# A graph-attention and mixture-of-experts kernel: six full tiles before the last scatters, one block, and shorter reciprocal roots

## The chip, the cores and the metric

One core of a Trainium2 chip (trn2) runs the kernel. The metric is device time in microseconds (us) of that core, the median of the runs. One further execution was recorded by the profiler; its rows are what this document reads. The engines are TensorE (PE; its weight loads are PEld), VectorE (DVE), ScalarE (ACT), GpSimd (POOL) and SyncE (SP), which here only issues DMAs and keeps their order. TensorE's clock has two levels, 2.4 GHz (granted clock 1.00) and 1.2 GHz (0.50).

## The reference, cut to what matters

`x` is 128 graphs x 128 nodes x 128 features, so 16384 tokens; `adj` is one 128 x 128 adjacency for all graphs. There are 8 experts with a hidden width of 512, and each token goes to its 2 best.

```python
h = layernorm(x)
Wh = h @ W
e = leaky_relu((Wh @ a1)[:, :, None] + (Wh @ a2)[:, None, :], 0.2)
att = softmax(where(adj == 0, -inf, e))
x = x + att @ Wh

t = layernorm(x).reshape(16384, 128)
top_p, top_idx = top_k(softmax(t @ Wr + br), 2)
w = top_p / top_p.sum()
xn = layernorm(t)
y_e = gelu((xn * ln_g[e] + ln_b[e]) @ W1[e] + b1[e]) @ W2[e] + b2[e]
out = x + sum over the two chosen e of w_e * y_e
```

All of it is float32; the two products of the experts are made of three products of parts (a float32r high part and a low part of each operand).

## The kernel before, in words

**Graph stage.** The first block takes the graphs in 16 octets of 8. A loop written out over i = -3 to 18 (`iterations`, line 982) interleaves the steps of several octets on each engine: in iteration i TensorE does the ranks of octet i-3, the transposes and logits of i-2, the attention product of i-1 and the front of i+1 (`pe_iteration`, line 886). VectorE (`dve_iteration`, line 947) does the normalisation of i-2, the scores of i, the residual of i-1 with the placing of i-3, and then a second group: moments of i+3, roots of i+2 and i-1 (`dve_roots`, line 566), choice of experts of i-2. Within a group, `alternate` (line 494) takes one operation of each stream in turn, so that the dependent operations of one stream hide in the other's; a wait in one stream holds all of them, since the engine is in order. `Chain.follow` is a wait on the engine's own semaphore, one per dependent operation. The reciprocal root has a seed by an integer operation (line 605) and three Newton steps of three operations (lines 611 to 620).

**Routing.** Each token has a slot for its lower-numbered expert (level 0) and one for the other (level 1). The ranks (`pe_ranks`, line 389) give the slots; `dve_place` (line 711) keeps the running end of each expert's region in `base` and writes the slots into one of four `stage` buffers of an octet. GpSimd scatters the rows of an octet with eight indirect DMAs into `first_rows` in DRAM (`scatter_rows`, line 118), octet by octet.

**Low parts and biases.** The weights of the experts are split into a high part by ScalarE (`act_highs1`, `act_highs2`) and a low part by VectorE (`dve_lows1`, line 862, six in iteration 17 and two in iteration 18; `dve_lows2`). The biases are products of TensorE (`pe_bias`, line 817; experts 0 to 3 in iteration 15, 4 to 7 in iteration 16).

**Hand-over.** After iteration 18 `dve_plan` (line 736) works out the table: for each of 76 tiles of 512 rows (38 of level 0, 38 of level 1) the first row, the expert and whether it differs from the tile two before; `dve_plan_rest` (line 793) works out which rows lie beyond an expert's end. SP writes zeros behind each expert's rows (`zero_tail`, line 111), waits for the table and the low parts, and loads the first weights (lines 1017 to 1025). Then the block ends, with a barrier over the engines, and a second block begins; its buffers (`xs`, `xT`, `hf`, `hs`, ...) take the memory of the first. There SP first waits for all scatters (line 1323).

**Tile stage.** In step t (`step_of`, lines 1329 to 1406) TensorE does the first layer of tile t (`pe_layer1`, line 1138; four chunks of three products, two chunks, then the transposes `pe_x` of tile t+1, line 1129, then two more), the output transposes of t-2 (`pe_y`) and the second layer of t-1 (`pe_layer2`, line 1150). ScalarE copies x (`act_x`), does Gelu and half of the high parts; VectorE does the low part of x (`dve_x`, line 1196), the other high parts (line 1207), low parts (1215) and the output (`dve_y`, 1218 to 1227). GpSimd scatters the results (`pool_y`, line 1229): level 0 into `second_rows`, level 1 into `out`. SP (line 1329) in step t loads the rows of tile t+2 (`sp_x`), its w1 once the first layer of tile t is done, w2 of t+1 once the second layer of t-1 is done, and in steps 1 to 5 writes the zeros of level 1 (one, two, two, one, one). The first six steps are written out, the rest are loops of six.

Of the kernel before, what the change touches and what calls it, by code (L numbers as in the profile page):

```python
# [39 lines left out]
WHOLE = float(2 ** 23)  # L40
ROOT_SEED = float(0x5f375980)


def moe_kernel(nc, x, adj, gnn_w, gnn_a, wr, br, ln_g, ln_b, w1, b1, w2, b2, out):
# [14 lines left out]
    U = 6  # L59
    FAR = float(2 ** 22)  # L60
    assert N == P and D == P and G % OCT == 0 and H % P == 0 and ROWS % TILE == 0 and NO % TOKR == 0

# [14 lines left out]
    with ExitStack() as whole:  # L77
# [17 lines left out]
        stage = [keep(f"stage{r}", [P, OCT, RS]) for r in range(NS)]  # L95
# [29 lines left out]
        to_route = whole.enter_context(ExitStack())  # L125

        def keep_to_route(name, shape, dt=F32):
            return to_route.enter_context(nc.sbuf_tensor(name, shape, dt))

        tok = [keep_to_route(f"tok{n}", [P, OCT, D]) for n in range(TOKR)]  # L130
        tok_in = [whole.enter_context(nc.semaphore(f"tok_in{n}")) for n in range(TOKR)]
        tri = keep_to_route("tri", [P, P], BF16)
        ones = keep_to_route("ones", [P, P], BF16)
        gw = keep_to_route("gw", [P, D])
        a1rep = keep_to_route("a1rep", [P, P])
        a2rep = keep_to_route("a2rep", [P, P])
        mask = keep_to_route("mask", [P, P], BF16)
        identb = keep_to_route("identb", [P, P], BF16)
        wrs = keep_to_route("wrs", [P, E])
        brs = keep_to_route("brs", [P, E])  # L140
        ranked = keep_to_route("ranked", [P, E])
        region = keep_to_route("region", [P, 2, E])
        kth = keep_to_route("kth", [P, TOKENS // TILE])
        jth = keep_to_route("jth", [P, NT1])
        within = keep_to_route("within", [P, CH])
# [5 lines left out]
        vecs = keep_to_route("vecs", [NV, P])  # L151
        cols = keep_to_route("cols", [P, NV])
# [9 lines left out]
        with ExitStack() as ctx:  # L162
# [13 lines left out]
            exp_try = sb("exp_try", [P, 1])  # L176
            small_in = sem("small_in")
# [7 lines left out]
            xn = sb("xn", [P, OCT, D])  # L185
            xnT = sb("xnT", [P, OCT, P])
            wh = [sb(f"wh{r}", [P, OCT, D]) for r in range(2)]
            um = sb("um", [P, OCT, P])
            ex = sb("ex", [P, OCT, P])
            prT = sb("prT", [P, OCT, P])  # L190
            xhT = sb("xhT", [P, OCT, P])
# [30 lines left out]

            ps_t = [ps(f"ps_t{h}", [P, HALF, P]) for h in range(2)]
            ps_wh = ps("ps_wh", [P, HALF, D])
            ps_u = [ps(f"ps_u{h}", [P, HALF, P]) for h in range(2)]
            ps_h = [ps(f"ps_h{h}", [P, HALF, D]) for h in range(2)]
# [4 lines left out]
            b1_m = ps_wh[:].rearrange("p b d -> p (b d)")[:, 0:E * HC]  # L231
# [50 lines left out]
            KT = TOKENS // TILE  # L282
            count = sb("count", [P, 2, E])
            tiles = sb("tiles", [P, 2, E])
            ends = sb("ends", [P, 2, E])


            filled = um[:].rearrange("p b n -> p (b n)")[:, 0:2 * E * KT].rearrange("p (l k) -> p l k", k=KT)
            past = sb("past", [P, 2, NT1, E + 1])
            hits = sb("hits", [P, 2, NT1, E])  # L290
            who = sb("who", [P, 2, NT1])
            before = sb("before", [P, 2, NT1])
            rowf = sb("rowf", [P, 2, NT1])
            live = sb("live", [P, 2, NT1])
            have = sb("have", [P, 2, NT1])
            idle = sb("idle", [P, 1])
# [269 lines left out]
            def dve_roots(dve, one, two, r):  # L566
# [41 lines left out]
                src, dst = seed, root[r]  # L608
                for _ in range(3):
                    chain.follow()  # L610
                    chain.mark(nc.vector.tensor_tensor(tiny[:, m, :], src[:, m, :], src[:, m, :], ALU.mult))
                    yield True
                    chain.follow()
                    chain.mark(nc.vector.scalar_tensor_tensor(tiny[:, m, :], tiny[:, m, :], -0.5, var[:, m, :],
                                                              ALU.mult, ALU.mult))
                    yield True
                    chain.follow()
                    chain.mark(nc.vector.scalar_tensor_tensor(dst[:, m, :], tiny[:, m, :], 1.5, src[:, m, :],
                                                              ALU.add, ALU.mult))
                    yield True  # L620
                    src, dst = dst, src
# [113 lines left out]

            def dve_plan(dve):

                chain = Chain(dve, plan_step)

                def link(ins):  # L740
                    chain.mark(ins)
                    chain.follow()


# [684 lines left out]
```

## Time and profile before

| | us |
|---|---|
| median of 3 runs | 807.1 (804.4 to 807.83) |
| the profiled execution's own time | 807.98 |
| its span, first to last instruction | 805.9 |
| busy: TensorE / VectorE / ScalarE / GpSimd | 727.3 / 660.5 / 590.7 / 439.8 |
| mean granted clock of TensorE | 0.956 |

The busy time is a mean over stages that differ, so the profile is to be read by stage: the graph stage until about 260 us, the hand-over, and the tiles from about 288 us on. A line of a group says: engine, line, operation, written tile <- read tiles, shape, count, busy us and mean ns, and behind it how long the engine had been idle just before such instructions and what ended that. Matmuls are pipelined, so that TensorE's busy time is not time at its peak; a float32 product of two operands counts as two matmul instructions, a transpose as one.

### The profile page before, as it was taken

What the parts mean: (1) busy time and instruction counts of PE and PEld (TensorE: products, weight loads), DVE (VectorE), ACT (ScalarE), POOL (GpSimd) and SP (SyncE); (2) the same over time, 40 slices, a digit from 0 to 9 for tenths busy, and PEclk for the clock granted to TensorE, in tenths of its full rate; (3) what the DMA queues carried; (4) which work ended last, traced back from release to release, by engine and by line L of the source; (5) the groups of instructions that cost most, each with busy time, mean ns of one, the idle gap of its engine ahead of it and who ended that gap; (6) DMA issues with size and microseconds to landing.
All of it is one profiled execution on the core that took longest, in us unless ns stands there. A gap on an engine that the chain in (4) does not pass through costs nothing.

```text
span 805.9 us, 19442 instructions
## 1 busy us (share of the span) xinstructions
PE 727.3 (90%) x4177; PEld 608.2 (75%) x4177; DVE 660.5 (82%) x2487; ACT 590.7 (73%) x1269; POOL 439.8 (55%) x462
## 2 busy tenths in 40 slices
PE   4899999999997078999999999999999999999993
PEld 2777788888886056887888888778878888888882
DVE  6799999999989647787888888878887888887882
ACT  4999899999972056776777777767777777777771
POOL 0005546555557503565666566665665666666666
PEclk9999999999986569999999999999999999999997
DMA  9603325222222948675757657796675647455431
GB/s 255 204 28 107 119 94 166 101 76 87 74 87 88 321 147 240 197 239 171 266 159 240 239 193 256 244 313 196 209 251 158 200 140 245 118 173 161 119 96 38
DMA packets 98785, 137.29 MB, mean 170 GB/s; under 512 B 11350, under 2 KB 79504, under 8 KB 98721
## 3 DMA queue, kind: packets, MB, share of 16 engines
q1 hardware_dynamic: 78848, 93.57, 37.6%
q0 software_dynamic: 18304, 42.39, 14.9%
q10 hardware_dynamic: 1568, 0.63, 0.3%
q8 instruction: 22, 0.36, 0.2%
q14 instruction: 43, 0.34, 0.1%
HBM read 53.19 MB, written 55.57 MB: 135 GB/s over the span
## 4 chain that ended last, share of the span: by engine, by line
PE 55%; DVE 17%; issue 8%; DMA 6%; POOL 5%; SPq 4%; ACT 4%; ACTq 0%; DVEq 0%; POOLq 0%
PE ps_l L1146 20%; PE ps_l L1158 19%; PE ps_x L1135 3%; PE ps_y L1167 3%; POOL first_rows L120 3%; DVE stage L544 2%; DVE bn L553 2%; DMA xs<-first_rows 2%; DVE bn L561 2%; PE ps_h L385 2%; POOL out L1233 2%; PE ps_t L321 1%; DMA xs<-second_rows 1%; SPq L1263 1%; DMA second_rows<-xs 1%
## 5 line engine op out<-in xcount | busy, mean ns | idle before, releaser
L1146 PE MATMUL ps_l<-xT,w1c 128*128 128x512 f32 x912 | 246.6, 407 | 1.5 <-DVE xT L1200 1.5
L1158 PE MATMUL ps_l<-hs,w2c 128*128 128x512 f32 x912 | 229.4, 400 | 0.0
L1239 POOL DMA_INDIRECT second_rows<-xs x152 | 154.3, 1015 | 130.8 <-DVE xs L1225 93.5
L1215 DVE TENSOR_TENSOR hs<-hf,hs 128x512 fp32r<-128x512 f32 x304 | 211.0, 700 | 11.2 <-ACT hs L1187 2.8
L1180 ACT ACTIVATE hf<-ps_l,bias 128x512 f32<-128x512 f32 x304 | 195.3, 688 | 23.7 <-PE ps_l L1146 9.4
L120 POOL DMA_INDIRECT first_rows<-stage x128 | 126.6, 989 | 143.5 <-DVE stage L730 108.4
L1233 POOL DMA_INDIRECT out<-xs x152 | 154.5, 1017 | 89.1 <-DVE xs L1225 51.7
L1146 PEld LDWEIGHTS ps_l<-xT,w1c 128*128 128x128 f32 x912 | 168.4, 192 | 36.1 <-issue 2.1
L1158 PEld LDWEIGHTS ps_l<-hs,w2c 128*128 128x128 f32 x912 | 165.9, 188 | 32.8
L1207 DVE CAST hs<-hf 128x512 fp32r<-128x512 f32 x152 | 77.9, 512 | 80.3 <-ACT hf L1180 79.2
L1193 ACT ACTIVATE yT<-ps_l,bias 128x512 f32<-128x512 f32 x76 | 52.5, 690 | 101.5 <-PE ps_l L1158 101.5
L1187 ACT CAST hs<-hf 128x512 fp32r<-128x512 f32 x152 | 94.5, 622 | 4.8
L1225 DVE SCALAR_TENSOR_TENSOR xs<-ps_y,xs 128x128 f32<-128x128 f32 x304 | 84.8, 339 | 0.0
L1135 PE MATMUL ps_x<-ident,xs 128*128 128x128 f32 x304 | 47.1, 278 | 33.3 <-DMA xs<-first_rows 30.3
L1135 PEld LDWEIGHTS ps_x<-ident,xs 128*128 128x128 f32 x304 | 37.9, 143 | 45.9 <-DMA xs<-first_rows 32.9
L1200 DVE TENSOR_TENSOR xT<-ps_x,xT 128x512 fp32r<-128x512 f32 x76 | 51.9, 683 | 15.3 <-ACT xT L1174 15.3
L456 ACT ACTIVATE xn<-tok,shift,root 128x128 f32<-128x128 f32 x128 | 52.6, 493 | 5.3 <-DVE shift L626 5.3
L1174 ACT CAST xT<-ps_x 128x512 fp32r<-128x512 f32 x76 | 44.0, 579 | 9.4 <-PE ps_x L1135 9.3
L428 ACT ACTIVATE ex<-ex,nbig 128x128 f32<-128x128 f32 x128 | 50.3, 410 | 0.0
L1167 PEld LDWEIGHTS ps_y<-ident,yT 128*128 128x128 f32 x304 | 38.1, 142 | 12.9 <-ACT yT L1193 2.6
L1167 PE MATMUL ps_y<-ident,yT 128*128 128x128 f32 x304 | 46.0, 274 | 1.8 <-ACT yT L1193 1.8
L358 PEld LDWEIGHTS ps_u<-a1rep,xnT 128*128 128x128 f32 x256 | 34.6, 196 | 16.4 <-issue 16.4
(151 smaller groups left out, 962.3 us busy)
## 6 DMA issues: line engine op xcount, KB each, us to landing
xs<-first_rows SPq DMA_DIRECT2D x38, 520.0 KB, 4.1
xs<-second_rows SPq DMA_DIRECT2D x38, 516.0 KB, 3.8
w1c<-w1s SPq DMA_DIRECT2D x31, 512.0 KB
w2c<-w2s SPq DMA_DIRECT2D x31, 512.0 KB
tok<-in_x SPq DMA_DIRECT2D x15, 512.0 KB, 4.2
first_rows<-zeros SPq DMA_DIRECT2D x8, 520.0 KB, 5.3
second_rows<-zeros SPq DMA_DIRECT2D x8, 516.0 KB, 4.9
second_rows<-xs POOLq DMA_INDIRECT x152
```

The lines of the kernel that those rows point to most:

```text
L120: nc.gpsimd.indirect_dma_start(out=firsts_dram, out_offset=bass.IndirectOffsetOnAxis(ap=stage[r][:, b, SLOT1:SLOT1 + 1].bitcast(I32), axis=0),
L1135: last = nc.tensor.transpose(ps_x[:, c, :], xs[q][:, c, XH - 1:XH - 1 + D], ident[:])
L1146: last = nc.tensor.matmul(ps_l1[c][:], w1c[r][:, a, c * P:(c + 1) * P], xT[r][:, b, :], start=(n == 0), stop=(n == 2))
L1158: last = nc.tensor.matmul(ps_l2[:], w2c[r][:, a, c * D:(c + 1) * D], hs[r][:, b, c, :], start=(c == 0 and n == 0), stop=(c == HC - 1 and n ...
L1167: last = nc.tensor.transpose(ps_y[:, c, :], yT[:, c * P:(c + 1) * P], ident[:])
L1180: nc.scalar.activation(hf[c][:], ps_l1[c][:], ACT.Gelu, bias=biases[:, ds(column + c, 1)]).then_inc(gelu_ok, 1)
L1187: nc.scalar.copy(hs[q % 2][:, 0, c, :], hf[c][:]).then_inc(acthigh_ok, 1)
L1207: nc.vector.tensor_copy(hs[q % 2][:, 0, c, :], hf[c][:]).then_inc(high_ok, 1)
L1215: nc.vector.tensor_tensor(hs[q % 2][:, 1, c, :], hf[c][:], hs[q % 2][:, 0, c, :].bitcast(F32), ALU.subtract).then_inc(low_ok, 1)
L1225: last = nc.vector.scalar_tensor_tensor(held, ps_y[:, c, :], xs[q][:, c, weight:weight + 1], held, ALU.mult, ALU.add)
L1233: nc.gpsimd.indirect_dma_start(out=out_rows, out_offset=bass.IndirectOffsetOnAxis(ap=xs[q][:, c, ID - 1:ID].bitcast(I32), axis=0), in_=xs[ ...
L1239: nc.gpsimd.indirect_dma_start(out=seconds_dram, out_offset=bass.IndirectOffsetOnAxis(ap=xs[q][:, c, 0:1].bitcast(I32), axis=0), in_=xs[q] ...
```

## The change

Three things are changed. First, in the root: one step of third order (four operations, its scale left out and made good in the next step's constants) and one Newton step take the place of three Newton steps.

Second, the tiles 0 to 5 (`EARLY` = 6) are taken from rows that are full of tokens after the first 13 octets (`SEEN` = 13). `dve_early` runs as a third stream in the second group of iteration 15, `pe_early` turns its result into a table at the start of iteration 16 on TensorE, and `dve_early_table` writes it after the first group of iteration 16. The logits of octet 14 wait for that table, as the two share a PSUM bank. SP fetches the rows of tiles 0 to 3 when octets 0 to 12 have been scattered.

Third, the two blocks are one, without the barrier. The graph stage's buffers and the tile stage's are laid over each other by hand: `hf` and `xT` over the stages of octets 12 and 13, `xs` and the second w2 buffer over `tok`, `hs` behind them; explicit waits guard the first use of each. The ranks of octet 15 stand on TensorE between the halves of tile 0's first layer, all low parts of w1 and the biases in iteration 17 on VectorE, followed by the low part of x of tile 0 and then the choice of octet 15. The full plan is 27 steps, 14 after VectorE's tile 0 and the rest after tile 1; TensorE spreads its result (`pe_planned`) at the end of its step 2, and VectorE writes the table (`dve_planned`) at the end of its step 2. The zeros of level 0 are written by SP after the first loads and in step 0, and SP waits for the table, all scatters and these zeros in step 4, ahead of tile 6.

```diff
-                src, dst = seed, root[r]
-                for _ in range(3):
-                    chain.follow()
-                    chain.mark(nc.vector.tensor_tensor(tiny[:, m, :], src[:, m, :], src[:, m, :], ALU.mult))
...
+                chain.mark(nc.vector.tensor_tensor(tiny[:, m, :], seed[:, m, :], seed[:, m, :], ALU.mult))
...
+                chain.mark(nc.vector.tensor_tensor(tiny[:, m, :], tiny[:, m, :], var[:, m, :], ALU.mult))
...
+                chain.mark(nc.vector.scalar_tensor_tensor(tiny[:, m, :], tiny[:, m, :], -10.0 / 3.0, tiny[:, m, :],
+                                                          ALU.add, ALU.mult))
...
+                chain.mark(nc.vector.scalar_tensor_tensor(seed[:, m, :], tiny[:, m, :], 5.0, seed[:, m, :],
+                                                          ALU.add, ALU.mult))
...
+                    if h == 0 and j == SEEN + 1:
+                        pe.wait_ge(early_table_ok, 3)
...
+            def pe_early(pe):
+                pe.wait_ge(early_ok, 1)
+                pe.wait_ge(lg_read, SEEN + 1)
+                pe.wait_ge(rank_read, SEEN)
+                for c in range(2):
+                    last = nc.tensor.matmul(plan_m[:, c, 0:EARLY], early[:, c:c + 1].to_broadcast([P, P]),
+                                            ident[:, 0:EARLY], start=True, stop=True)
+                last.then_inc(early_ps, 1)
...
+            def dve_tables(dve, first, end, dead, done):
+                rows, experts = plan_m[0:1, 0, first:end], plan_m[0:1, 1, first:end]
+                nc.vector.tensor_scalar(table[:, 0, first:end], rows, dead, None, ALU.add).then_inc(done, 1)
+                nc.vector.tensor_copy(table[:, 1, first:end], experts).then_inc(done, 1)
+                nc.vector.tensor_scalar(table[:, 2, first:end], experts, float(HC + 1), None, ALU.mult).then_inc(done, 1)
+                new = max(first, 2)
+                dve.wait_ge(done, 2)
+                nc.vector.tensor_tensor(table[:, 3, new:end], table[:, 1, new:end], table[:, 1, new - 2:end - 2],
+                                        ALU.not_equal).then_inc(done, 1)
...
+            def dve_planned(dve):
+                dve.wait_ge(planned_ps, 1)
+                dve_tables(dve, EARLY, NT, float(NL * CAP), table_ok)
...
+                if i == NO + 1:
+                    dve_lows1(dve, range(E))
                     dve_bias(dve)
+                    dve_x(dve, 0, 0)
...
+                if isinstance(t, int) and t == 0:
+                    act.wait_ge(scattered[SEEN % NS], 16 * OCT * (SEEN // NS + 1))
...
+                    graphs_sp(sp)
+                    sp.wait_ge(early_table_ok, 4)
                     for r in range(NS):
+                        sp.wait_ge(scattered[r], 16 * OCT * ((SEEN - 1 - r) // NS + 1))
+                    sp.wait_ge(h_read, 2 * NO - 2)
+                    for t in range(AHEAD):
+                        sp_x(sp, t, t, 0, False)
+                    sp.wait_ge(low2, E)
...
+                    sp.wait_ge(low1, E)
+                    load_weights(sp, e, 0, w1c, w1all, 2 * H, w1_in)
...
+                        if isinstance(t, int) and t == EARLY - 2:
+                            sp.wait_ge(table_ok, 4)
+                            for r in range(NS):
+                                sp.wait_ge(scattered[r], 16 * OCT * (NO // NS))
+                            sp.wait_ge(tails_zero[0], 16 * (NL + 1))
...
+                        if isinstance(t, int) and t == 0:
+                            pe_ranks(pe, NO - 1)
...
+                        if isinstance(t, int) and t < 2:
+                            for _ in range(PLAN_STEPS[t]):
+                                next(plan, None)
+                        if isinstance(t, int) and t == 2:
+                            dve_planned(dve)
```

## Rows read from the trace of the kernel before

**Rows 1.** Windows: stretch, us, busy us of each engine, PEclk, DMA share, GB/s.

```profile
126.00:139.00 13.00, 12.48 (x103) 10.99 (x102) 12.72 (x88) 12.16 (x40) 7.62 (x9) 1.00 0.40 132
...
250.00:260.00 10.00, 5.84 (x27) 5.52 (x27) 8.98 (x31) 1.94 (x7) 7.63 (x8) 0.50 0.26 94
260.00:270.00 10.00, 0.99 (x11) 0.81 (x10) 9.05 (x31) 0.00 (x0) 7.88 (x9) 0.50 0.70 233
270.00:280.00 10.00, 0.00 (x0) 0.00 (x0) 5.76 (x18) 0.00 (x0) 4.23 (x5) 0.50 1.02 344
...
290.00:300.00 10.00, 10.00 (x41) 8.02 (x40) 7.21 (x13) 8.26 (x14) 0.00 (x0) 0.79 0.25 75
300.00:310.00 10.00, 10.00 (x51) 8.23 (x50) 7.51 (x17) 8.12 (x14) 1.94 (x2) 1.00 0.47 139
```

**Rows 2.** Waits from 254 to 290 us: total, times, longest.

```profile
PE ps_x L1135 <- DMA xs<-first_rows: 24.9, 1, 24.9
```

**Rows 3.** The chain of waits, three landings on it: start, us, what.

```profile
274.49 6.14 DMA first_rows<-stage
...
282.15 3.66 DMA xs<-first_rows
...
311.26 6.34 DMA xs<-first_rows
```

**Rows 4.** The timeline from 238 to 265 us, all engines.

```profile
241.77 1.95 PE L344 MATMUL ps_m<-wrs,xhT 128*128 128x8 f32 x16 [0.24 <-ACT xhT L410]
...
242.41 1.64 DVE L553 BATCH_NORM_STATS2 bn<-stage 128x6 f32<-128x128 f32 x8
...
244.19 0.22 DVE L661 TENSOR_TENSOR lg<-ps_m,ratio 128x64 f32<-128x64 f32 x1
...
251.33 4.08 DVE L866 SCALAR_TENSOR_TENSOR w1s<-w1s,cols 128x512 fp32r<-128x512 f32 x6
...
259.54 0.85 PE L397 MATMUL ps_m<-base,ident 128*128 128x144 f32 x2 [3.90 <-DVE hot L702]
...
260.30 0.69 PE L401 MATMUL ps_m<-hot,ones 128*128 128x128 bf16 x8
...
261.77 0.29 DVE L730 TENSOR_REDUCE stage<-chosen 128x16 int32<-128x128 f32 x1
...
264.73 0.99 POOL L120 DMA_INDIRECT first_rows<-stage  x1 [0.28 <-POOL stage L470]
```

**Rows 5.** The timeline: first and last operation that write the table.

```profile
271.31 0.34 DVE L783 TENSOR_SCALAR table<-before 1x76 int32<-1x76 f32 x1
...
271.95 0.27 DVE L789 TENSOR_TENSOR table<-who 1x74 int32<-1x74 f32 x1
```

**Rows 6.** The timeline: six products of the first layer, twice.

```profile
288.46 2.90 PE L1146 MATMUL ps_l<-xT,w1c 128*128 128x512 f32 x6 [1.49 <-DVE xT L1200]
...
296.15 1.65 PE L1146 MATMUL ps_l<-xT,w1c 128*128 128x512 f32 x6
```

**Rows 7.** The chain of waits in a middle octet: two root operations among others.

```profile
126.63 0.09 DVE tiny L611
...
126.88 0.10 DVE tiny L614
```

**Rows 8.** The timeline of the first pass: two root operations alone.

```profile
9.65 0.17 DVE L614 SCALAR_TENSOR_TENSOR tiny<-tiny,var 128x8 f32<-128x8 f32 x1
9.85 0.17 DVE L618 SCALAR_TENSOR_TENSOR root<-tiny,seed 128x8 f32<-128x8 f32 x1
```

**Rows 9.** The timeline: TensorE's wait for the rows of tile 5.

```profile
317.65 0.75 PE L1135 MATMUL ps_x<-ident,xs 128*128 128x128 f32 x4 [2.78 <-DMA xs<-first_rows]
```

**Rows 10.** Instructions on xs from 280 to 330 us: ns min/median/max; landings.

```profile
L1239 POOL DMA_INDIRECT second_rows<-xs x12: 982/986/1298, 307.8 to 327.7; - x12
...
DMA to landing us min/median/max: 3.7/4.9/6.2
```

**Rows 11.** Groups by line from 500 to 700 us: VectorE's copies of the high parts.

```profile
L1207 DVE CAST hs<-hf 128x512 fp32r<-128x512 f32 x60 | 31.1, 518 | 31.4 <-ACT hf L1180 31.3
```

More of the change, by code:

```diff
@@ L292, in moe_kernel @@
[L292 to L295, printed above, removed]
-            idle = sb("idle", [P, 1])
+            full = sb("full", [P, E])
+            sums0 = [sb(f"sums0_{n}", [P, HALF + E]) for n in range(3)]
+            ends0 = sb("ends0", [P, 1 + E])
+            past0 = sb("past0", [P, E])
+            before0 = sb("before0", [P, 1])
+            taken = sb("taken", [P, E])
@@ new lines, in moe_kernel @@
+            early = sb("early", [P, 2])
+            past = sb("past", [P, 2, 1 + E])
+            hits = sb("hits", [P, 2, E])
+            hits2 = sb("hits2", [P, 2, E])
+            who = sb("who", [P, 2])
+            before = sb("before", [P, 2])
+            rowf = sb("rowf", [P, 2])
+            live = sb("live", [P, 2])
+            have = sb("have", [P, 2])
+            offset = sb("offset", [P, 2])
+            planned = sb("planned", [P, 3, 2])
+            idle = sb("idle", [P, 1])
@@ new lines, in dve_plan @@
+                chain.follow()
+                yield step(nc.vector.tensor_tensor(ends[:], sums[2][:, :, HALF:], sums[2][:, :, 0:E], ALU.add))
+                chain.follow()
+                yield step(nc.vector.tensor_scalar(idle[:], ends[:, 1, E - 1:E], -1.0, float(NT1), ALU.mult, ALU.add))
+                chain.follow()
+                yield step(nc.vector.tensor_scalar(ends[:, 1, :], ends[:, 1, :], idle[:], None, ALU.add))
+                chain.follow()
+                yield step(nc.vector.tensor_tensor(tiles[:], ends[:], tiles[:], ALU.subtract))
@@ new lines, in dve_plan, with pe_planned @@
+                chain.follow()
+                yield step(nc.vector.tensor_tensor(planned[:, 2, :], have[:], live[:], ALU.mult))
+                nc.vector.tensor_tensor(planned[:, 0, :], rowf[:], live[:], ALU.mult).then_inc(planned_ok, 1)
+                chain.follow()
+                yield True
+            def pe_planned(pe):
+                pe.wait_ge(planned_ok, 1)
+                pe.wait_ge(rank_read, NO)
+                for c in range(3):
+                    for l, (first, end) in enumerate(((EARLY, NT1), (NT1, NT))):
+                        last = nc.tensor.matmul(plan_m[:, c, first:end], planned[:, c, l:l + 1].to_broadcast([P, P]),
+                                                ident[:, 0:end - first], start=True, stop=True)
+                last.then_inc(planned_ps, 1)
@@ L973, in dve_iteration @@
                 streams.append(dve_lows2(dve, LOWS2.get(i, ())))
+                if i == NO - 1:
+                    streams.append(dve_early(dve))
                 alternate(*streams)
@@ L1110, in moe_kernel @@
+            ps_x = graphs_of(3)
+            ps_l1 = [bank[n] for n in (4, 5, 6, 0)]
+            ps_l2 = bank[1]
+            ps_y = graphs_of(2)
             x_in = [sem(f"x_in{r}") for r in range(U)]
```

539 lines of the change are left out of this document (300 added, 239 removed).

## Prediction, made before the kernel was run

> **What bounds the kernel now.** I read the windows of each stage first, then the waits, then the chain of waits, then the timeline around the hand-over. The reader is to see a hole between two busy stages. In the graph stage VectorE works 12.72 of 13.00 us and TensorE 12.48, and from 290 us on TensorE works without a pause; between 260 and 280 us it has next to nothing, while DMA goes to its limit [rows 1]. TensorE waits 24.9 us there, until the first tile's rows have landed [rows 2]. Neither the last octet's mathematics nor the planning holds it: the slots of octet 15 are known at 262.06 us [rows 4], but GpSimd issues the scatters one behind another, the last landing at 280.63; only then may the first tile's 520 KB be fetched (282.15, plus 3.66 us) [rows 3]. The tiles' first product starts at 288.46 [rows 6]. From there the order is 76 tiles that TensorE paces, so the end moves about as that start moves, less what is put between tiles.
>
> **The sum.** The profiled execution took 807.98 us against a span of 805.9 and a median of 807.1; the sum is a difference made on that execution, set against the median.
>
> *The third Newton step.* Nine dependent small operations become seven per pass. Where the streams alternate, such an operation holds the chain for 0.09 to 0.10 us [rows 7], so a pass saves 0.19; about 12 passes lie in the part where VectorE is on the chain: 2.3 us. In the two start-up passes the operations stand alone, 0.20 apart [rows 8]: up to 0.8 more. TensorE has only 0.5 us of slack per octet [rows 1], and where it paces the stage the saving is nothing. Bounds 0 and 3.3; I take 2.0, nearer the upper end because the middle octets' chain goes through VectorE.
>
> *Early table.* The 15 small operations of dve_early alternate with the streams of iteration 15; at 0.1 to 0.2 us each they cost 1.5 to 3 us of VectorE, and VectorE sat idle 1.30 us just after, waiting for attention products, so about nothing is left on the path (bounds 0 and 1.7). pe_early is four passes of the kind of the logits, 1.95/16 = 0.12 us each [rows 4]: 0.5. **The new wait** is the one that costs: the logits of octet 14 now wait for the third operation of dve_early_table, since both use the same PSUM bank. That table follows the residual and the moments of octet 15, which end at 242.41 + 1.64 = 244.05 [rows 4]; plus 0.5 for pe_early and 0.65 for the tables (the same four operations took 0.91 us [rows 5]) gives 245.2. The logits started at 241.77 [rows 4]. Behind them on TensorE stand the bias products and ranks of octet 14; on VectorE the choice of octet 14 waits, and with it, because the streams alternate, the root of octet 15. So everything from the reading of the logits (244.19 [rows 4]) moves by 3.1 us.
>
> *Start of tile 0.* SP can fetch the rows of tiles 0 to 3 at about 246, when the table is there and octet 12 has landed; four transfers of 520 KB have 15 us, and a load lands in 3.7 to 6.2 us [rows 10]. They are hidden, and so is the first w2 load ahead of the w1 loads. Last comes w1: all eight low parts (eight times 4.08/6 = 0.68 us) now run from 251.33 + 3.1 = 254.4 to 259.8, then SP's wake-up 0.3 and a landing of about 4.1 (range 3.7 to 6.2 [rows 10]): 264.2. The x side is earlier: the logits of octet 15 end 3.1 later, at 258.7, then 1.1 us of transposes, 0.6 on ScalarE, 0.7 on VectorE: 261.1. With the 2.0 of the roots the first product starts at 262.2, against 288.46: **26.3 us earlier**. The Gelu table load (1.3 us) now follows the last exponential at about 264, beside the ranks.
>
> *Given back.* The ranks of octet 15 stand between the products of tile 0: from 259.54 to 260.99 [rows 4], 1.45 us. pe_planned is six small products, 0.7. The full plan's 27 steps stand behind tiles 0 and 1 on VectorE; chained ones are 0.20 apart [rows 8], free ones 0.1, some 2.6 and 2.1 us, where a tile leaves VectorE 2 x 31.4/60 = 1.05 us idle [rows 11] and the first two have no output work (1.3 us more). Then dve_planned waits for TensorE and adds 2 us ahead of tile 3. Of these I let 2.0 show as late xT of tiles 2 and 4; bounds 0 and 4.5. Against it stands the old pause of 2.78 us at tile 5 [rows 9], whose rows were asked for at 311.26, behind two writes of zeros, and took 6.34 us [rows 3]. Its order on SP is unchanged, so it comes again, but a TensorE made late by VectorE waits less: 1.2 us back. In all 1.45 + 0.7 + 2.0 - 1.2 = 3.0. The old planning chain itself (262 to 272) was hidden beside the scatters and brings nothing by going.
>
> 26.3 - 3.0 = **23.3 us**; 807.1 - 23.3 = 783.8, say **784**.
>
> *The gate behind the six tiles.* Tile 6 needs all scatters. Octet 15's slots now come after its ranks, which wait behind half of tile 0: 262.2 + 2.9 + 1.45 + 1.1 = 267.7. GpSimd, free at 264.73 before [rows 4], starts at 267.9; from there to the start of the eighth issue it took 274.49 - 264.73 = 9.8 us, and 6.14 to land [rows 3]: 283.8. SP comes to that wait after four tiles. Tile 0 has 2.9 + 1.45 + 1.1 + 2.9 = 8.3 us, the others 200/30 = 6.7 (two copies a tile, 60 in 200 us [rows 11]): 262.2 + 8.3 + 20 = 290.5. It is hidden with 6 us to spare. If the cover went, each microsecond past about 294 would be TensorE idle. GpSimd's issue takes 986 ns in the median beside tiles [rows 10], so VectorE's work does not visibly stretch it. The Trainium skill, "SBUF — State Buffer", section "SBUF: two separate sides", speaks against this part: it says a fp32 copy of VectorE within SBUF locks GpSimd out of the port it writes descriptors through, so an indirect DMA waits for the copy. By that rule each of the two copies per tile would hold one issue for its length; by the rows' copy of 518 ns [rows 11] that is an estimated 2 us on eight issues, still inside the 6, so the sum by either is the same and only the gate's margin shrinks; the issues' maximum of 1298 ns [rows 10] agrees in part.
>
> **The rivals.**
> *A, the early start is worth less: 791.* DMA carries in 25 us the early rows and weights (4 MB), three octets of scatters and zero writes; a w1 landing of 6.2 instead of 4.1 is 2.1, no gain from the roots 2.0, the plan's whole 4.5 on the path instead of 2.0 another 2.5: 784 + 6.6. For it: DMA is full at 270 to 280 [rows 1]. Against: at 250 to 260 its share is 0.26.
> *B, worth more: 778.* The pause at tile 5 goes with the slow stretch behind it (2.8, and 2.9 instead of 1.4 for six products), the plan hides fully (2.0): 784 - 1.6 - 1.5 - 2.0, with the roots at 3.3: 778. For it: VectorE's idle time per tile. Against: SP's order is the same.
> *C, the gate: 789.* Octet 15 lands 9 us or more later than I have it; tile 6 waits about 5. Against: the margin above. That would be the change not doing in full what it says, six tiles not covering the tail.
> *D, slower: 821.* After the hole, in which the granted clock is 0.50 (1.2 GHz) [rows 1], TensorE starts its tiles at that level: six products take 2.90 us at 288.46 and 1.65 at 296.15 [rows 6], when it is full again (2.4 GHz; 1.00 in 300 to 310 [rows 1]). The early tiles are cut by ranks, by late xT and by the plan; if these pauses kept the clock at 1.2 GHz through all six, a tile of 6.7 us would take twice that: six times 6.7 is 40, less about 3 that either kernel pays at its start, less 23 gained: 14 slower. It decides from (23 + 3)/6.7, about four tiles at low clock, on. For: the pause of 2.78 us [rows 9] did end in half clock. Against: with no pause in 300 to 310 it stayed full [rows 1]. The Trainium skill, "TensorE: Matmul & The Clock Gate", section "HAM oscillation", describes this case, a loop whose every round waits for a DMA and so starts every round slow; the trace agrees for the one long pause only.
>
> **The numbers.** Forecast 0.60, own range 779 to 789; A 0.18; B 0.15; C 0.04; D 0.03. A measurement of this kernel tells about 0.5% (4 us) from no change. A, B and C all stay on the fast side; faster 0.95, slower 0.03, and 0.02 for within 0.5%, a start delayed by both A and C with more. The range reaches past A and B, 774 to 796, for the unknown landing and clock.
>
> **What would show it.** Right: the first product of the tiles near 262; eight low parts in one row ending near 258; logits of octet 14 some 3 us later relative to the transposes ahead of them; seven root operations per pass and an octet period near 12.8 instead of 13.0; the ranks inside tile 0; no wait of TensorE for rows at tile 6; the last scatter of octet 15 landing before SP's turn at tile 4. Wrong: first product past 268 (A), a pause at tile 6 (C), a granted clock of 0.5 beyond tile 1 (D), or a period unchanged at 13.0 (roots worth nothing).

## The result, and the profile after it

The changed kernel takes 797.02 us (median of 4 runs, 794.88 to 798.82), the kernel before 807.47 in the same series; the ratio is 0.9873, 95% interval 0.9834 to 0.9913. It is 10.4 us faster, where 23.3 were forecast; 797.0 lies 1 us above the top of the stated range, 774 to 796. The profiled execution took 796.96 us against a span of 795.2:

```profile
span 795.2 us, 19442 instructions
...
PE 735.5 (92%) x4193; PEld 614.5 (77%) x4193; DVE 651.2 (82%) x2474; ACT 592.4 (74%) x1269; POOL 438.4 (55%) x461
```

The windows after, with the columns of [rows 1]:

```profile
240.00:250.00 10.00, 8.02 (x43) 7.56 (x43) 4.94 (x30) 2.40 (x4) 5.04 (x6) 0.50 0.33 97
250.00:260.00 10.00, 10.00 (x58) 9.69 (x59) 7.83 (x40) 3.02 (x8) 4.25 (x5) 0.56 0.82 278
260.00:270.00 10.00, 3.70 (x16) 2.98 (x16) 7.49 (x27) 2.96 (x6) 6.93 (x7) 0.61 0.65 244
270.00:280.00 10.00, 9.35 (x48) 7.58 (x48) 8.09 (x28) 8.06 (x13) 5.91 (x8) 0.88 0.67 221
280.00:290.00 10.00, 9.51 (x52) 7.74 (x51) 9.72 (x35) 5.65 (x9) 3.27 (x4) 1.00 0.85 281
290.00:300.00 10.00, 4.23 (x15) 3.16 (x14) 3.71 (x8) 3.27 (x5) 4.10 (x4) 0.66 0.75 234
```

The hole of [rows 1] is gone: from 270 to 290 us TensorE works 18.9 of 20 us. But there is a second hole, 5.8 us wide, from 290 to 300, and all of 240 to 250 passes at the low level of the clock. The timeline of TensorE, its last logits, the first products of three tiles and the two waits for rows:

```profile
245.32 3.55 PE L389 MATMUL ps_m<-wrs,xhT 128*128 128x8 f32 x16 [1.98 <-DVE table L854]
248.72 6.96 PE L952 MATMUL ps_wh<-cols,w1s 128*128 128x1 f32 x32
...
267.39 1.65 PE L1250 MATMUL ps_u<-xT,w1c 128*128 128x512 f32 x3 [6.30 <-DMA w1c<-w1s]
...
289.02 0.94 PE L1250 MATMUL ps_u<-xT,w1c 128*128 128x512 f32 x3
...
296.44 1.11 PE L1237 MATMUL ps_u<-ident,xs 128*128 128x128 f32 x4 [5.77 <-DMA xs<-first_rows]
297.20 1.63 PE L1250 MATMUL ps_h<-xT,w1c 128*128 128x512 f32 x3
...
303.07 0.86 PE L1250 MATMUL ps_u<-xT,w1c 128*128 128x512 f32 x3
...
313.83 1.11 PE L1237 MATMUL ps_u<-ident,xs 128*128 128x128 f32 x4 [2.66 <-DMA xs<-first_rows]
...
320.30 0.86 PE L1250 MATMUL ps_u<-xT,w1c 128*128 128x512 f32 x3
```

The tiles start at 267.39, 21.1 us before the 288.46 of [rows 6], and not the 26.3 forecast. Tile 6 starts at 320.30, 10.5 before (the timeline of before has it at 330.79), and that is the whole gain: the spans of the two executions (795.2 and 805.9) differ by no more, 10.7. So 10.6 us are given back in six tiles. The transposes of tile t+1 stand in the middle of tile t, so the wait at 296.44 is that for the rows of tile 4, within tile 3; from tile 3's first product (289.02) to tile 4's (303.07) are 14.05 us, against 6.47 before: 7.6 given back at one place. Tiles 0 to 3 (267.39 to 289.02) take 21.6 instead of 18.4, 3.2 more. The old pause [rows 9] comes one tile later, at tile 6, and costs what it did.

What the rows of tile 4 waited for is on SP's queue. The chain of waits, start, us, what, from the moment at which the first zero write may go; L116 and L117 are `zero_tail`, L1375 and L1376 the register loads ahead of a tile's weights, L1368 the fetch of tile 4's rows:

```profile
272.14 0.28 SPq L116
...
277.43 1.42 SPq L117
278.89 0.83 SPq L1375
...
281.20 0.88 SPq L116
...
285.70 0.92 SPq L1375
...
291.74 0.40 SPq L1368
```

Seven writes of zeros, with the register load that each needs, take 6.8 us (four, 272.1 to 278.9) and 4.5 us (three, 281.2 to 285.7); between and behind them stand the register loads and tests of three weight loads (6.5 us) and one zero write of level 1 (1.1). Only then, 19.6 us after the first write, SP asks for the rows of tile 4: 10.5 us after tile 2 has begun (281.23), where in the kernel before it was 2.4 us after. SP could not begin sooner: it had waited 6.4 us for the placing of octet 15, as only then the end of each expert's rows is known (`tails`).

```profile
SPq L116 <- DVE tails L862: 6.4, 1, 6.4
```

It is its last wait. From 272.14 until it asks for the rows of tile 6 at 307.49 its own work sets the time of each fetch. In before the level-0 writes ran from 263.2 to 273.8 us, beside the scatters, while TensorE waited anyway.

### The profile page after: what moved, and what is told of

Its sections match the earlier page's. It is cut to its first block, busy times and chain, and to the rows that moved or that the text cites. A ratio compares the mean times of both kernels' runs of the same rounds, so it can differ in the third digit from the quotient of the medians.

```text
span 795.2 us, 19442 instructions
## 1 busy us (share of the span) xinstructions
PE 735.5 (92%) x4193; PEld 614.5 (77%) x4193; DVE 651.2 (82%) x2474; ACT 592.4 (74%) x1269; POOL 438.4 (55%) x461
## 4 chain that ended last, share of the span: by engine, by line
PE 59%; DVE 18%; DMA 7%; issue 6%; SPq 4%; ACT 4%; POOL 2%; ACTq 0%; DVEq 0%; POOLq 0%
PE ps_t L1264 20%; PE ps_h L1250 10%; PE ps_t L1250 5%; PE ps_u L1250 5%; PE ps_u L1237 3%; PE ps_wh L1275 3%; DVE stage L589 3%; DVE bn L598 2%; DMA xs<-first_rows 2%; PE ps_h L430 2%; DVE bn L606 2%; PE ps_t L364 2%; DMA second_rows<-xs 2%; PE ps_wh L952 2%; DVE stage L706 1%
## 5 line engine op out<-in xcount | busy, mean ns | idle before, releaser
L1264 PE MATMUL ps_t<-hs,w2c 128*128 128x512 f32 x912 | 231.4, 402 | 0.0
L1264 PEld LDWEIGHTS ps_t<-hs,w2c 128*128 128x128 f32 x912 | 165.9, 188 | 34.4
L1250 PE MATMUL ps_h<-xT,w1c 128*128 128x512 f32 x456 | 138.8, 413 | 0.0
L1306 ACT ACTIVATE yT<-ps_t,bias 128x512 f32<-128x512 f32 x76 | 52.4, 689 | 104.2 <-PE ps_t L1264 104.2
L1293 ACT ACTIVATE hf<-ps_h,bias 128x512 f32<-128x512 f32 x152 | 104.8, 690 | 2.9 <-PE ps_h L1250 2.8
L1250 PEld LDWEIGHTS ps_h<-xT,w1c 128*128 128x128 f32 x456 | 81.4, 192 | 14.2
L1338 DVE SCALAR_TENSOR_TENSOR xs<-ps_wh,xs 128x128 f32<-128x128 f32 x304 | 84.8, 338 | 0.0
L1250 PE MATMUL ps_u<-xT,w1c 128*128 128x512 f32 x228 | 66.2, 399 | 7.4 <-DMA w1c<-w1s 6.3
L1250 PE MATMUL ps_t<-xT,w1c 128*128 128x512 f32 x228 | 66.5, 400 | 0.0
L1237 PE MATMUL ps_u<-ident,xs 128*128 128x128 f32 x304 | 47.5, 280 | 11.9 <-DMA xs<-first_rows 10.6
L1237 PEld LDWEIGHTS ps_u<-ident,xs 128*128 128x128 f32 x304 | 37.9, 144 | 24.8 <-DMA xs<-first_rows 13.6
L1293 ACT ACTIVATE hf<-ps_t,bias 128x512 f32<-128x512 f32 x76 | 52.5, 690 | 0.8 <-PE ps_t L1250 0.8
```

The costliest lines, as they stand in the source:

```text
L1237: last = nc.tensor.transpose(ps_x[:, c, :], xs[q][:, c, XH - 1:XH - 1 + D], ident[:])
L1250: last = nc.tensor.matmul(ps_l1[c][:], w1c[r][:, a, c * P:(c + 1) * P], xT[r][:, b, :], start=(n == 0), stop=(n == 2))
L1264: last = nc.tensor.matmul(ps_l2[:], w2c[r][:, a, c * D:(c + 1) * D], hs[r][:, b, c, :], start=(c == 0 and n == 0), stop=(c == HC - 1 and n ...
L1293: nc.scalar.activation(hf[c][:], ps_l1[c][:], ACT.Gelu, bias=biases[:, ds(column + c, 1)]).then_inc(gelu_ok, 1)
L1338: last = nc.vector.scalar_tensor_tensor(held, ps_y[:, c, :], xs[q][:, c, weight:weight + 1], held, ALU.mult, ALU.add)
```

## The experiments

The times of one series of runs are compared with the kernel before on the same chip: 807.36 us for e1 to e4, 806.56 for e5 to e8, 808.23 for e9 to e12.

**e1 and e2: more tiles fetched ahead.** The rows of tiles 4 and 5 (or 4 alone) are fetched together with those of tiles 0 to 3, in front of the zero writes.

```diff
-            AHEAD = 4
+            AHEAD = 6
```

> The changed kernel, with the rows of all six early tiles fetched ahead (AHEAD 6 instead of 4). Theory (SP's queue): the pause of 5.77 us of TensorE at tile 4 comes from SP, which reaches the fetch of tile 4 only at 291.7 us, behind seven writes of zeros at about 1.8 us each and its own waits; fetched ahead, the pause and the slow stretch behind it (about 1.4) go, and some of the one at tile 6: 797.0 - 7 to 9 = 788 to 790, with tile 0's first product still near 267. Rival (DMA is full, not SP): the fetch would be late wherever it stands; two more fetches ahead load the DMA earlier, w1 lands later, 796 to 799.

> Only tile 4 more is fetched ahead (AHEAD 5). Theory (SP's queue): the pause at tile 4 goes, but tile 5's fetch now stands where tile 5's stood in the kernel before the change, behind two writes of zeros, so a pause of 1 to 3 us comes at tile 5; 789 to 794, between the changed kernel and e1. Rival (DMA is full): no change, 796 to 799.

e1 took 791.15 us (ratio 0.9793, 0.9762 to 0.9824), e2 791.91 (0.9803, 0.9767 to 0.9839). The timeline of e1, TensorE and SP:

```profile
264.59 1.65 PE L1250 MATMUL ps_u<-xT,w1c 128*128 128x512 f32 x3 [4.22 <-DMA w1c<-w1s]
306.65 1.11 PE L1237 MATMUL ps_u<-ident,xs 128*128 128x128 f32 x4 [6.30 <-DMA xs<-first_rows]
...
287.38 13.02 SPq L117 DMA_DIRECT2D second_rows<-zeros  x5
301.67 0.40 SPq L1368 DMA_DIRECT2D xs<-first_rows  x1
```

The pause of 5.8 us leaves tile 4 and stands before the first tile that is fetched behind the zero writes: tile 5 in e2 (6.53 us, rows asked for at 296.55), tile 6 in e1 (6.30, asked for at 301.67). So it is not that tile's data, but the place of its fetch in SP's queue; that it is not the scatters either, for which SP would wait ahead of tile 6, e6 shows. Both kernels come out 3.5 to 4.4 us under e5 by the ratios, though the intervals still overlap. In their traces no second pause follows: the old one at tile 6 is swallowed by the moved one.

**e3 and e4: the roots alone.** e3 is the changed kernel with three Newton steps again, e4 the kernel before with the new roots, its only edit (shown, cut).

```diff
-                for _ in range(3):
...
+                chain.mark(nc.vector.scalar_tensor_tensor(tiny[:, m, :], tiny[:, m, :], -10.0 / 3.0, tiny[:, m, :],
+                                                          ALU.add, ALU.mult))
...
```

> The changed kernel with the three Newton steps back (nine operations instead of seven in each pass). Theory: the shorter root brought 1.0 us in the graph stage (the reading of the logits in iteration 15 moved from 231.34 to 230.33), so this is 0.5 to 2 slower than the changed kernel: 797.5 to 799. Rival (the forecast's term of 2.0, or 3.3 at most): 799 to 800.3. Rival (roots worth nothing): 796 to 797.5.

> The kernel before with the shorter root alone. Theory: its graph stage ends 1 us sooner, and since the scatters of the last octets are issued one behind another, octet 13 to 15, the hand-over follows only as far as the scatters start sooner: 0.5 to 1.5 us faster than the kernel before, 806 to 807. Rival: 2 to 3.3 faster, 804 to 805.5. A gain in the graph stage that the scatters swallow: 807 to 808.

e4 took 808.39 us (12 runs), ratio 1.0000 with an interval of 0.9976 to 1.0023; e3 took 793.93 (0.9825, 0.9790 to 0.9861), beside 794.67 of the changed kernel (e5: 0.9847, 0.9818 to 0.9877). No time comes from the roots that these runs can tell; e4's interval leaves room for 1.9 us. The timeline shows how little it is. The reading of a logits group marks one octet; here the one of iteration 7 and that of iteration 14, first in the changed kernel, then in e3:

```profile
121.65 0.22 DVE L719 TENSOR_TENSOR lg<-ps_m,ratio 128x64 f32<-128x64 f32 x1
...
215.44 0.23 DVE L719 TENSOR_TENSOR lg<-ps_m,ratio 128x64 f32<-128x64 f32 x1
```

```profile
122.17 0.22 DVE L706 TENSOR_TENSOR lg<-ps_m,ratio 128x64 f32<-128x64 f32 x1
...
216.36 0.22 DVE L706 TENSOR_TENSOR lg<-ps_m,ratio 128x64 f32<-128x64 f32 x1
```

Seven octets take 93.79 us with seven root operations and 94.19 with nine: 0.06 us an octet, where 0.19 was forecast. The other pair, the kernel before (94.46) and e4 (93.65), gives 0.12. The middle octets are 13.6 us apart with either root.

**e5: the changed kernel again**, as the level for the three that follow.

> The changed kernel unchanged, on the chip of the three runs sent with it, since executions of one kernel here lie up to 4 us apart. Theory: 795 to 798, as before; with e3's 793.9 beside it the shorter root would then be worth nothing that can be measured. Rival: if this comes to about 792, the chip of e1 to e4 was a faster one, and e1 and e2 have to be read against it.

It took 794.67 us (0.9847, 0.9818 to 0.9877), its first product at 267.87, its pauses 5.84 us at tile 4 and 2.39 at tile 6.

**e6: the zero writes spread.** Six tiles ahead as in e1, and the level-1 writes, which stood in steps 1 to 5, go out one at a time in steps 4 and 5 and in the turns of the loop behind.

```diff
-                        if isinstance(t, int) and 1 <= t < HEAD:
-                            for n in range(1, NL + 1):
-                                if n % (HEAD - 1) == t - 1:
-                                    zero_tail(sp, 1, n)
+                        if isinstance(t, int) and t in (HEAD - 2, HEAD - 1):
+                            zero_tail(sp, 1, t - HEAD + 2 + NL - 1)
+                        if second is False and not isinstance(t, int) and q == 2:
+                            zero_tail(sp, 1, turn - HEAD // U + 1)
```

> e1 (six tiles fetched ahead) with the seven writes of zeros of level 1 taken out of SP's steps 1 to 5: two stay in steps 4 and 5, five go into steps 8, 14, 20, 26 and 32. Theory (SP's queue): in e1 the pause only moved, to tile 6 (6.30 us), whose fetch SP reached at 301.7, behind five of these writes; with them gone SP reaches it near 293 and the pause of TensorE at tile 6 falls under 1 us: 791 - 6 to 8 = 783 to 785. Rival (the gate: octet 15's scatters or the zeros land late): the fetch still waits until about 300, and the time stays at 789 to 792. Rival (DMA is full at this point): the fetch is early but lands late, 787 to 790.

789.09 us (0.9775, 0.9742 to 0.9808), not 783 to 785; in time it can't be told from e1. The windows show that the mechanism is right:

```profile
290.00:300.00 10.00, 10.00 (x53) 8.24 (x52) 8.96 (x23) 7.96 (x14) 6.61 (x7) 1.00 0.29 88
300.00:310.00 10.00, 10.00 (x49) 8.12 (x48) 8.89 (x21) 6.91 (x12) 5.50 (x6) 1.00 0.75 232
310.00:320.00 10.00, 10.00 (x54) 8.20 (x53) 8.03 (x17) 8.27 (x14) 6.72 (x7) 1.00 0.69 187
```

No pause at any of tiles 4 to 6, and the clock stays full. SP asks for the rows of tile 6 at 297.71 and does not wait for scatters on the way, so the scatters were not what held tile 6 in e1. Two things in its trace work against the gain: its octets came later by chance (first product at 267.33, e1's at 264.59), and it waits 5.1 us in six places for rows after 325 us, where e1 waits 2.8 in four. The spread writes are not shown to cause those waits: e10, with the same writes, has 2.9, and the kernel before, without them, 5.5.

**e7: no wait for the table.** The early table's products use the bank of the graph scores, so the logits of octet 14 need not wait for VectorE's tables; the wait moves to the first layer of tile 0.

```diff
+            early_m = bank[3][:, 0:2 * EARLY].rearrange("p (c t) -> p c t", t=EARLY)
...
-                    if h == 0 and j == SEEN + 1:
-                        pe.wait_ge(early_table_ok, 3)
...
-                pe.wait_ge(lg_read, SEEN + 1)
-                pe.wait_ge(rank_read, SEEN)
+                pe.wait_ge(u_read, 2 * NO - 1)
...
                     pe.wait_ge(u_read, 2 * NO - 1)
+                    pe.wait_ge(early_table_ok, 3)
```

> The changed kernel with the early table's products in the bank of the scores instead of that of the logits, so that the logits of octet 14 wait for nothing new. Theory: the 2.0 us (2.8 in e1) that TensorE waits there go, the first product of tile 0 comes 2 to 3 us sooner, and the end as well, if the pause at tile 4 does not eat it (its fetch hangs on SP's queue, which starts from octet 15's placing and so moves too): 2 to 3 faster than e5. Rival (the clock, not the wait, sets this stretch): under 1 faster.

791.69 us (0.9804, 0.9775 to 0.9834), 3.0 under e5, with intervals that just overlap. Its timeline, then that of e6:

```profile
244.87 1.95 PE L388 MATMUL ps_m<-wrs,xhT 128*128 128x8 f32 x16 [0.24 <-ACT xhT L454]
...
263.18 1.65 PE L1249 MATMUL ps_u<-xT,w1c 128*128 128x512 f32 x3 [3.71 <-DMA w1c<-w1s]
```

```profile
247.21 1.92 PE L392 MATMUL ps_m<-wrs,xhT 128*128 128x8 f32 x16 [2.85 <-DVE table L857]
...
267.33 1.65 PE L1253 MATMUL ps_u<-xT,w1c 128*128 128x512 f32 x3 [4.20 <-DMA w1c<-w1s]
```

These two compare well: both read the logits of iteration 15 at the same time (230.72 and 230.44) and both have the clock back for the last logits (0.99 and 1.00 in 243 to 249). From that reading to the first product are 32.5 us without the wait and 36.9 with it. In six executions with the wait and no other edit to this stretch (after, e1, e2, e5, e6, e9) it is 36.7 to 37.3, whichever level of the clock the last logits met. So kernels with the wait start their tiles 4.4 us later (4.2 to 4.8 over these six). 3.65 of these 4.4 lie ahead of the low parts, the rest in the landing of the weights, 4.26 us in e6 and 3.47 in e7, which is not known to belong to the wait. And part of the 3.65 comes behind the wait itself: in the changed kernel the placing of octet 14 waits another 1.82 us for the ranks, which stand on TensorE behind the bias products; in e7 it waits for nothing.

```profile
257.01 0.29 DVE L779 TENSOR_TENSOR chosen<-hot,ps_m 128x128 f32<-128x128 bf16 x1 [1.82 <-PE ps_m L446]
...
257.54 5.38 DVE L996 SCALAR_TENSOR_TENSOR w1s<-w1s,cols 128x512 fp32r<-128x512 f32 x8
```

```profile
253.71 0.23 DVE L778 TENSOR_TENSOR chosen<-hot,ps_m 128x128 f32<-128x128 bf16 x1
...
254.17 5.38 DVE L994 SCALAR_TENSOR_TENSOR w1s<-w1s,cols 128x512 fp32r<-128x512 f32 x8
```

**e8: low parts moved into the idle time.** Four of the eight low parts of w1 run while VectorE waits for those logits.

```diff
                    dve_early_table(dve)
+                    dve_lows1(dve, range(0, 4))
```

> The changed kernel with four of the eight low parts of w1 moved into VectorE's idle time ahead of the logits of octet 14 (3.5 us). Theory: the w1 load waits for the eighth low part, so it is issued 2.7 us sooner and tile 0 starts 2 to 2.7 sooner: 2 to 2.7 faster than e5. Rival (TensorE's bias products at half clock set the placing of octet 14, and choice and low parts then push it): 0 to 1 faster.

The timeline shows them and the start:

```profile
245.17 2.74 DVE L996 SCALAR_TENSOR_TENSOR w1s<-w1s,cols 128x512 fp32r<-128x512 f32 x4
248.86 0.22 DVE L719 TENSOR_TENSOR lg<-ps_m,ratio 128x64 f32<-128x64 f32 x1 [0.85 <-PE ps_m L389]
```

```profile
263.34 1.65 PE L1251 MATMUL ps_u<-xT,w1c 128*128 128x512 f32 x3 [2.35 <-DMA w1c<-w1s]
```

The logits are read when they were (248.86, after: 248.91), and tile 0 starts 4.5 us before e5's: 2.7 by the low parts, 1.5 because the weights landed in 2.96 us and not in 4.47, and 0.3 because the octets came sooner. The median, 793.69 us (0.9842, 0.9809 to 0.9874), is only 1.0 lower; the profiled execution was the fastest of six, 789.53. The times do not decide whether it gains; e12 does.

**e9: level-1 writes spread, four tiles ahead.** As e6, but with `AHEAD = 4`.

> The changed kernel, with its six early tiles, its first four still fetched ahead, and only the zero writes of level 1 taken out of the program's steps 1 to 5 and issued one at a time in the loops after. Theory (SP's queue): in the changed kernel seven zero writes at about 1.8 us each stand between the start of tile 0 and the fetch of tile 4's rows. Three of them lie in step 1 and go; so that fetch is issued some 5 us sooner, near 286 instead of 291.7, the pause ahead of tile 4 (5.8 us) falls under 1 us, and the time is 5 to 6 us under that of the changed kernel of the same chip. Rival (the transfer itself is slow, because scatters and weights load the DMA engines in that stretch): the landing comes later by as much as the issue is earlier, the pause stays over 4 us and the time within 2 us.

792.99 us (0.9808, 0.9782 to 0.9834). The expectation misread the program: it put three of the seven writes into step 1. All seven are level 0, four ahead of step 0 and three in it, and they stayed; only one of level 1 left. The chain of waits has the fetch 1.2 us earlier and a landing of 3.75 us instead of 4.7, so the pause falls from 5.77 to 3.52 us, not under 1. The pause at tile 6 is gone with the other level-1 writes: that one was theirs.

```profile
290.50 3.75 DMA xs<-first_rows
294.29 1.12 PE ps_u L1240 x4
```

What is left stands behind the seven level-0 writes; no run takes these away, so their share is read from the queue and not tried.

**e10 to e12: both causes taken away.** e10 is e6 with e7's bank; e11 adds two early low parts; e12 is e6 with four early low parts and without the bank.

> Both causes taken away together: six tiles fetched ahead and the zero writes spread over the loops (which gave 789.1 us, 0.9775), and the early table's products in a bank of their own, so that the last logits wait for no table (alone 3.0 us under the changed kernel). Theory (the two act in different stretches, before and after the start of tile 0, and add): 785 to 787 us, ratio 0.973 to 0.975, tile 0's first product at 263 to 264 and no pause over 1 us at tiles 4 to 6. Rival (what starts sooner is lost again in the wait for the last scatters or for rows): 789 us as without the bank of its own, with a pause of over 2 us back at tile 6.

> As e10_bank_spread, and two of the eight low parts of layer 1's weights are made in VectorE's idle time before the last logits are read. Theory (the low parts stand in series behind the tables ahead of tile 0, 0.65 us each): 1.3 us sooner at tile 0, 784 to 786 us. Rival (they delay the reading of the last logits, which then stands on the path itself): 786 to 788 us, the logits read later by what was moved.

> Six tiles fetched ahead and the zero writes spread, without the bank of its own, and four of the eight low parts in the time in which VectorE waits for the last logits. Theory (while the logits wait for the table, VectorE is idle for some 3.5 us, so four low parts at 0.65 us cost nothing there and save 2.6 us behind): 786 to 787 us. Rival (no gain over the spread writes alone, as the early low parts on the changed kernel gave only 1 us in the time although tile 0 started 4.5 us sooner): 789 us.

785.40 us (0.9715, 0.9691 to 0.9739), 785.17 (0.9716, 0.9692 to 0.9741) and 784.09 (0.9698, 0.9673 to 0.9723). All three are faster than either kernel, and the intervals do not tell them apart. e12 beats e6 clearly, so the early low parts do gain, but by the ratios it is 6 us where its first product (265.78) comes only 1.6 sooner; where the rest comes from is open. e10's timeline:

```profile
241.12 1.95 PE L391 MATMUL ps_m<-wrs,xhT 128*128 128x8 f32 x16 [0.24 <-ACT xhT L457]
...
262.96 1.65 PE L1252 MATMUL ps_u<-xT,w1c 128*128 128x512 f32 x3 [7.23 <-DMA w1c<-w1s]
```

Its last logits start 3.8 us before e7's, yet its first product comes at the same time. The cause stands in its chain of waits, the weights' landing:

```profile
255.91 7.00 DMA w1c<-w1s
```

7.00 us, against 3.47 in e7. The windows from 255 to 261 us have the DMA share at 1.06: six tiles' rows, scatters and weights together. In e11 and e12 this landing takes 5.92 and 5.57, in the six kernels that fetch four tiles ahead 2.96 to 4.47, and 4.3 in e1 and e6, which fetch six but ask for the weights later. So part of what asking sooner could bring is lost in it. It may be why e12, without the bank, does as well as e10; no run tries it. The low parts of e11 bring nothing for another reason, the rival of its expectation. The logits are there at 244.4, but VectorE makes its low parts first and reads them 18.1 us after those of iteration 15, where e7 read them after 16.8; the weights are asked for no sooner than in e7 (28.9 us after that reading in both):

```profile
244.95 1.42 DVE L997 SCALAR_TENSOR_TENSOR w1s<-w1s,cols 128x512 fp32r<-128x512 f32 x2
...
246.37 0.22 DVE L721 TENSOR_TENSOR lg<-ps_m,ratio 128x64 f32<-128x64 f32 x1
```

## Why the prediction was wrong, point by point

It said 784, range 774 to 796, and the kernel takes 797.0; the direction was right, the size was not. The 13 us lie in two steps, 5.2 at the start and 7.6 behind it.

**The step that failed: the queue of SP behind the early loads.** "Its order on SP is unchanged, so it comes again" was said of the old pause, and true of it. But the change moved the seven level-0 zero writes from beside the scatters to between the fetches of tiles 0 to 3 and that of tile 4, and they were given no term. They hold SP's queue for 11.3 us, and the late fetch behind them costs 7.6 us of the path: a pause of 5.77 us, and 1.8 for products at the low clock behind it. That the place in the queue makes the pause, e1, e2 and e6 show by moving it and by removing it. The level-0 writes' share is an estimate: 11.3 us sooner, at 280.4, the fetch would have landed 4.7 us later, at 285.1, well before TensorE was ready for it (290.67). The step about the gate compared octet 15's landing with the moment at which SP comes to its wait; it never asked whether SP would be on time. The Trainium skill, "Perfetto Trace Analysis", section "DMA Optimizations", says that it may make sense to give inputs and outputs each an issuing engine of their own, above all around loops and control flow. Here the loads stood behind the stores on one queue, with this pause of 5.77 us; no run tries two queues.

**The second: the start, 262.2 forecast, 267.4 measured.** From the reading of the logits of iteration 15 to the first product the forecast has 32.9 us (262.2 less the 231.34 of before less 2.0), the trace 37.1. All of these 4.2 us lie ahead of the low parts. The new wait was seen and costed at 3.1; e7 against e6 has it at 3.65. The other 3.6 us are the chain around it, which was costed at before's speed: at the low level of the clock the logits took 3.55 us instead of the 1.95 of [rows 4], and the bias products behind them 6.96, where before had 4.41. Even e7, with no wait and the clock back for its last logits, starts them 14.2 us after the reading of iteration 15, where before had 10.4 (231.34 to 241.77); its clock was 0.50 from 237 to 243 and before's 0.79. In e10, the same program up to there, the clock was at 0.85 and they started 10.9 us after; its low parts begin 20.2 us after that reading, before's 20.0, e7's 23.5. So without the wait and with the clock back only 0.2 of the excess is left, and 3.3 came and went with the clock, which no edit set. The low parts were rightly put on the path and rightly sized (5.4 us), and so was the weights' landing (4.32 for 4.1). The last 1.0 us is the root term: iteration 15 came 1.0 earlier, not 2.0.

**The roots: 2.0 forecast.** Bounds 0 to 3.3 held, and the value was nearer 0 to 1. The forecast reasoned that the streams of VectorE hold the chain in the middle octets; 0.06 to 0.12 us an octet says that shortening them is in part covered by something else. What covers it was not tried. The test named for it, a period of 12.8 instead of 13.0, could not be held: 13.0 was the width of the window of [rows 1], and the octets of the kernel before are 13.6 us and more apart there (137.27 to 151.09, 13.8).

**Given back, 3.0 forecast, 10.6 measured.** The ranks (270.11 to 271.39, 1.3) and `pe_planned` (1.43, twice the 0.7) stand where they were put, in the 3.2 us that tiles 0 to 3 take more; so the 2.0 for late xT was generous. The old pause did not shrink by 1.2: it came again, at tile 6, with 2.66 for 2.78. The rest is the 7.6 at tile 4, which the forecast had at nothing.

**The gate** held: octet 15's eight scatters were issued from 272.83 to 283.67 us, 10.8 us for 10.7 before, with single issues of 0.96 to 1.35. SP came to it only at 306 us, late by its queue, so this run puts little strain on it; but e6 and e10, which ask for tile 6 at 297.71 and 292.57, wait for no scatter either. By the rule of the Trainium skill, "SBUF — State Buffer", section "SBUF: two separate sides", as the prediction used it, the issues would have been an estimated 2 us longer; they were 0.1 longer. Rival C did name a pause for rows and its size of about 5 us, but with the wrong place and cause: it was at tile 4 and by the queue, and C had tile 6 and the landing. **Rival A** (791, start late) was half of the truth, by another route: neither the landing nor the plan, but the wait and the low clock. **D** did not happen: the last products of tile 0, from 272.96, already ran at full speed, the windows have 1.00 from 273 on, and the pause of 5.8 us cost 1.8 us of slow products and not a lasting state (1.6 to 2.8 behind the pauses of 3.5 to 6.5 us in e1, e2, e3, e5 and e7 to e9).

With both steps repaired, e10 starts its tiles at 262.96, has no pause in tiles 4 to 6 and takes 785.4 us, near the 784 of the forecast. That is in part luck: the start at 262.2 was forecast with a wait that e10 has not and a landing of 4.1 us where e10's took 7.00, and 3.0 us were to be given back in the first tiles, where e10's six take 1.6 less than before's (40.76 and 42.33). The profiled execution took 780.33, 5 us under the median of its six.

## What to carry to other kernels

When work is moved past a queue that issues transfers, write that queue out in order with a duration for each entry, register loads included, and compare each fetch with the moment at which it must be there; here seven entries of 1.1 to 2.8 us stood ahead of the fetch whose lateness undid a third of what the early start brought. If a pause may have such a cause, fetch one more transfer ahead: a pause that moves with the first late fetch is the queue's. And a wait for a shared PSUM bank can cost more than its own length: here it held TensorE for 2.0 to 2.9 us and moved the low parts by 3.65, as it pushed the ranks behind it. So look first for a bank that is free at that time.

## What the runs showed of the hardware that was not expected

A register load on SP took 0.26 to 0.28 us at 272 to 274 and again from 288.4 to 291.3 us, and between 274 and 288 us 0.34 to 0.93, mostly 0.67 or more, beside scatters and a DMA share of 0.97 (276 to 288 us). One issue there took 1.42 us instead of 0.38. So a zero write, 1.1 to 1.2 us otherwise, took 1.5 to 1.8 three times and 2.8 once. Which of the other transfers lengthens the loads was not tried.

TensorE's clock came back at different times in kernels whose program is the same up to there. The windows of e7 and of the changed kernel from 243 to 249 us:

```profile
243.00:249.00 6.00, 5.76 (x56) 5.50 (x56) 5.26 (x33) 2.30 (x4) 2.79 (x3) 0.99 0.13 46
```

```profile
243.00:249.00 6.00, 4.02 (x20) 3.71 (x18) 2.52 (x16) 1.92 (x4) 4.34 (x5) 0.50 0.37 95
```

TensorE was busy throughout 237 to 243 us in both, and at 0.50 in both. e7 lacks the wait, but the kernels with it differ among themselves too: e1, e2, e6 and e12 had the clock back in these 6 us (0.84 to 1.00), the changed kernel, e5, e8 and e9 had not (0.50). Beside that, most executions have an octet of 14.9 us among those of 13.6, at one of three places (ending near 110, 123 or 230 us; e4 has two). The four kernels just named with the clock at 0.50 are those whose long octet ends at 230 us, right ahead of this stretch; the four others had it earlier or not at all. That is a coincidence of eight traces, its cause is open. So a single execution can be 1.3 us late at the hand-over by chance, more than the roots were worth, and the runs of one kernel spread over 2 to 10 us.
